# Edge attention of a graph network on one core: two edge columns per step, blocks of 56 rows, harmonics copied to the partitions by DMA

## The chip, the cores and the metric

The kernel is one program on one core of a Trainium2 chip. It computes four graph layers in a row on a graph of 6,250 nodes and 200,000 edges. The metric is the device time of the whole program in microseconds, as the median of several runs.

## The reference, cut to what matters

Edges are sorted by their destination node `dst`. All four layers gather a row for each edge and reduce over the edges of a node; the third one, the one that is changed, is an attention with an outer product in it:

```python
h = jnp.maximum(_layernorm(x), 0.0)
x = x + L0(h, src, dst, ...)            # three rounds of logsumexp over edges
x = x + L1(...)                         # weighted sum over edges, two linear layers
x = x + L2(...)                         # the layer below
x = x + L3(...)                         # three graph attention rounds

# L2: D = 64 features, S = 9 harmonics, H = 8 heads of 16
q   = (h @ Wq)                                   # per node, 128 wide
x_e = h[edge_src_of_edge]                        # [E, 64]
k   = sum_s sh[:, s] * (x_e @ Cqk[:, s, :]) * wk # [E, 128], wk and wv: a small net of edge_attr_64
v   = sum_s sh[:, s] * (x_e @ Cv[:, s, :])  * wv # [E, 128], sh: edge_attr_9
attn  = (q[dst] * k) summed within each head     # [E, 8]
alpha = softmax of attn over the edges of a node
upd   = sum over the edges of a node of alpha * v
out   = batch_norm(h @ W_self + upd @ W_out)
```

## The kernel before, in words

The edges lie as 128 chunks of 1568 edges: partition c of a tile holds chunk c, and a *column* is one edge of each chunk, 128 edges. The function `edges_attention` (L1071) works through the 1568 columns of the attention layer, and all five engines run their own stream of instructions, held together by semaphores.

For every column:

- GpSimd (POOL) issues two indirect DMAs in `gathers` (L566): 128 rows of 512 bytes of `table_hh` (the features of the source node, twice side by side) into `xg`, and 128 rows of `table_q` into `qg`. It works in groups of G = 14 columns: 14 gathers of `xg`, then 14 of `qg`, into one of two buffers. It may refill a buffer when VectorE has finished the last column of the group that was in it (semaphore `left`, L1129). Before each group it copies 14 source and 14 destination indices and does one small addition on `holder` (L1130, L1131, L556).
- SyncE (SP) loads per group the rows of `edge_net` (the per-edge weights wk and wv, computed and stored earlier) into `wg`, and the harmonics, split into three bf16 parts, into `sh` (L1142, L1143). It also stores a finished block of records (L1148).
- TensorE (PE), in `turn`, spreads the harmonics over the partitions with five bf16 matmuls against the 0/1 matrix `pick` (L1184) and transposes the column's `xg` (L1185); both go to PSUM. Later it multiplies the outer product `zt`, 5 pieces of 128 rows, with the fixed tensor `c_w` (L1197), 128 x 256 of output. An f32 matmul appears in the trace as two matmul instructions.
- ScalarE (ACT) copies the transposed features from PSUM to SBUF (L1208).
- VectorE (DVE), in `outer`, multiplies the spread harmonics with the features into `zt`, 640 elements per partition (L1244). After the product it forms k with two multiplies (L1298, L1300), v with one (L1301) and the eight logits with a reduction (L1305), each 128 elements wide.

Softmax and sum over the edges of a node are done as scans along the columns, in *blocks* of T2 = 28 columns. The `tail` of a block is cut into 28 pieces, one of which VectorE does in each column of the following block: 8 running maxima (L1257), the differences for the exponentials (L1261 to L1265), 8 scans for the denominators (L1269), four multiplies of the values with their exponentials (L1274), and 128 scans of the values over 28 elements, 7 or 8 in each of the last 18 columns (L1282). After the last column the tail of the last block runs by itself.

What sets the order: TensorE does `turn(c + 1)` before the product of column c, VectorE does `outer(c + 1)` before the tail piece and the k and v work of column c. `turn` waits for the gathered rows (`filled`) and the edge data (`inputs`) at the first column of each group:

```python
if t == 0:
    pe.wait_ge(filled[b].sem, i * (64 * G) + 32 * G * (u // 2 + 1))
    pe.wait_ge(inputs[b].sem, i * 64 + 32 * (u // 2 + 1))
```

The bf16 parts of the harmonics are made in the layer before this one, in `edges_weighted_sum`: ScalarE loads f32 pieces, VectorE splits them in six steps per block (L986 to L992), ScalarE stores them to `sh_parts`. After the attention, `collect` gathers the last record of each node and joins them, and `attention_layer` then loads `w_out`, `w_self` and the batch norm vectors in a step of its own (L341).

## Time and profile before

| | us |
|---|---|
| median of 3 runs | 20841.49 (20832.76 to 20854.31) |
| the profiled execution, its time | 20849.36 |
| its span | 20847.6 |

| engine | busy us | share of the span |
|---|---|---|
| PE (matmul) | 8315.9 | 40% |
| PEld (weight load) | 5649.3 | 27% |
| DVE | 11597.0 | 56% |
| ACT | 2557.4 | 12% |
| POOL | 14129.7 | 68% |

How to read it: the profile describes one execution by the hardware profiler, so sums are made against its span, 20847.6 us; its own time is 1.8 us above that. The shares are averages over stages that are bound by different engines, so they say little about one stage. The attention stage alone runs from about 9112 us to 14043 us of the span, a quarter of the program. A time in brackets behind a row, as in `[2.1 <-DMA ...]`, is the idle time of the engine just before it and what ended it. A name such as `xg<-table_hh` is output<-input; buffer numbers are left out.

### The profile page before, as it was taken

How to read it: one execution, taken by the hardware profiler on the slowest of the kernel's cores; microseconds unless marked ns; L12 is line 12 of the kernel's file. 1: busy time of each engine (PE TensorE's matmuls, PEld its weight loads, DVE VectorE, ACT ScalarE, POOL GpSimd, SP SyncE). 2: the span in 40 equal slices, each digit the busy share in tenths (PEclk: the TensorE clock that was granted, in tenths of full speed). 3: DMA queues.
4: the chain of work that ended last, by engine and by line, in shares of the span. 5: the costliest groups of instructions: out<-in, count | busy, mean ns of one | idle time of the engine just before them, and what ended most of it. 6: DMA issues, size and time to landing. Idle time of an engine off the chain costs nothing. (4 is left out here: it accounts for less than half of the span.)

```text
span 20847.6 us, 159676 instructions
## 1 busy us (share of the span) xinstructions
PE 8315.9 (40%) x35509; PEld 5649.3 (27%) x35509; DVE 11597.0 (56%) x41329; ACT 2557.4 (12%) x5201; POOL 14129.7 (68%) x15237
## 2 busy tenths in 40 slices
PE   4555345435554000179999999982000100010000
PEld 2322222222222000057777777762000000000000
DVE  6777566656665333358888888883333333333233
ACT  2222222222232000001111111110000000000000
POOL 5777477757774777636666666654777677767776
PEclk6555555555555555569999999995555555555555
DMA  2333233323333222123333333331222222212222
GB/s 89 118 124 115 86 123 116 127 89 118 130 118 100 61 60 64 57 69 112 112 112 112 112 112 112 112 105 28 56 53 56 46 52 56 53 47 54 53 56 56
DMA packets 653462, 1785.93 MB, mean 86 GB/s; under 512 B 321050, under 2 KB 346588, under 8 KB 582748
## 3 DMA queue, kind: packets, MB, share of 16 engines
q1 hardware_dynamic: 151068, 963.90, 12.8%
q0 software_dynamic: 468928, 590.93, 12.5%
q10 hardware_dynamic: 32832, 223.60, 2.6%
q8 instruction: 281, 4.60, 0.1%
q14 instruction: 353, 2.89, 0.1%
HBM read 901.25 MB, written 876.19 MB: 85 GB/s over the span
## 5 line engine op out<-in xcount | busy, mean ns | idle before, releaser
L566 POOL DMA_INDIRECT got<-table,index x6272 | 5986.1, 954 | 1892.4 <-issue 1892.1
L566 POOL DMA_INDIRECT got<-table_a,index x4704 | 4449.4, 946 | 1418.8 <-issue 1418.8
L561 DVE COPY index<-src_i 128x49 int32 x224 | 50.3, 225 | 7141.4 <-DMA got<-table_a,index 3980.9
L1197 PE MATMUL banks<-c_w,zt 128*128 128x256 f32 x15680 | 3798.0, 391 | 86.6 <-DVE zt L1244 86.6
L1197 PEld LDWEIGHTS banks<-c_w,zt 128*128 128x128 f32 x15680 | 3022.8, 201 | 466.6 <-DVE zt L1244 103.3
L483 PE MATMUL banks<-ident,tail_m 128*64 128x128 f32 (+1 forms) x4 | 1.6, 406 | 6241.5 <-PEq L1565 6199.7
L639 PE MATMUL banks<-ea,w 64*128 64x256 f32 (+1 forms) x1600 | 945.5, 692 | 2896.6 <-ACT hid L755 2851.6
L566 POOL DMA_INDIRECT xg<-table_hh,index x1568 | 1503.7, 959 | 523.9 <-issue 523.8
L566 POOL DMA_INDIRECT qg<-table_q,index x1568 | 1534.8, 979 | 477.9 <-issue 477.9
L483 PEld LDWEIGHTS banks<-ident,tail_m 128*64 128x64 f32 (+1 forms) x4 | 0.6, 143 | 6242.4 <-issue 6242.4
L660 PE MATMUL banks<-w,hid 128*128 128x256 f32 x3136 | 1632.2, 675 | 0.0
L1244 DVE TENSOR_TENSOR zt<-banks,xt 128x640 f32<-128x640 f32 x1568 | 1278.0, 817 | 212.9 <-ACT xt L1208 212.3
L1282 DVE TENSOR_TENSOR_SCAN rec<-fall,rec,vv 128x28 f32<-128x28 f32 x7296 | 1395.0, 263 | 0.0
L639 PEld LDWEIGHTS banks<-ea,w 64*128 64x128 f32 x1600 | 393.0, 304 | 3404.7 <-ACT hid L755 2979.9
L1507 DVE TENSOR_TENSOR_SCAN rec<-banks,rec,got 128x49 f32<-128x49 f32 x6144 | 1306.4, 297 | 3.4
L694 DVE TENSOR_TENSOR_SCAN rec<-banks,rec,got 128x49 f32<-128x49 f32 x5664 | 1203.3, 289 | 185.8 <-ACT got L776 185.8
L682 DVE TENSOR_TENSOR_SCAN rec<-banks,rec,got 128x49 f32<-128x49 f32 x6144 | 1303.9, 290 | 0.0
L660 PEld LDWEIGHTS banks<-w,hid 128*128 128x128 f32 x3136 | 917.7, 323 | 479.2 <-issue 341.0
L1208 ACT ACTIVATE xt<-banks 128x128 f32<-128x128 f32 x1568 | 431.3, 277 | 4146.0 <-PE banks L1185 4145.7
L485 PE MATMUL banks<-ident,rec 128*64 128x128 f32 x7 | 2.9, 416 | 2064.2 <-PEq L959 2064.2
L1184 PE MATMUL banks<-sh,pick 27*128 27x128 bf16 x7840 | 711.0, 218 | 226.4 <-DMA qg<-table_q,index 226.4
L1515 ACT ACTIVATE banks<-banks 128x49 f32<-128x49 f32 x96 | 18.8, 196 | 6064.6 <-DVE banks L1502 6064.6
(331 smaller groups left out, 12090.4 us busy)
## 6 DMA issues: line engine op xcount, KB each, us to landing
record<-rec SPq DMA_DIRECT2D x96, 3136.0 KB, 14.2
wg<-edge_net SPq DMA_DIRECT2D x112, 1792.0 KB
record<-rec SPq DMA_DIRECT2D x96, 1617.0 KB, 5.5
edge_net<-net_out ACTq DMA_DIRECT2D x64, 2048.0 KB
record<-rec SPq DMA_DIRECT2D x57, 2016.0 KB
got<-table,index POOLq DMA_INDIRECT x6272, 2.4
got<-table_a,index POOLq DMA_INDIRECT x4704, 2.4
edge_net<-net_out ACTq DMA_DIRECT2D x32, 2176.0 KB
```

The source lines that it names most:

```text
L561: v.tensor_copy(index, src_i[:, bass.ds((i * 2 + b + 2) * T, T)])
L566: nc.gpsimd.indirect_dma_start(where[:, t, :], None, source, bass.IndirectOffsetOnAxis(ap=index[:, t:t + 1], axis=0)).then_inc(filled, 16)
L639: nc.tensor.matmul(hid_bank[:, 0:w * P], w1[:, :], ea[:, c:c + w, :].rearrange("k c e -> k (c e)"), start=True, stop=True).then_inc(net_hi ...
L660: last = nc.tensor.matmul(out_bank[:, k * 2 * O:(k + 1) * 2 * O], hid[g % 2][:, k * P:(k + 1) * P], w2[:, :], start=False, stop=k == w - 1)
L682: last = v.tensor_tensor_scan(now[:, :, f], flags, got[b][:, :, f], past[:, T - 1, f:f + 1], ALU.add, ALU.max)
L694: last = v.tensor_tensor_scan(now[:, :, D + f], fall[:, :, k], got[b][:, :, f], past[:, T - 1, D + f:D + f + 1], ALU.mult, ALU.add)
L1184: nc.tensor.matmul(w[:, k * P:(k + 1) * P], pick[:, k, :, :].rearrange("r a d -> r (a d)"), sh[b][:, t, :], start=True, stop=True)
L1197: last = nc.tensor.matmul(bank[6 + q][:, 0:2 * O], zt[q][:, k, :], c_w[:, k, :], start=k == 0, stop=k == K5 - 1)
L1208: s.activation(xt[c % 2][:, :], wide[c % 2][:, K5 * P:(K5 + 1) * P], ACT.Copy).then_inc(xt_ready.sem, 1)
L1244: v.tensor_tensor(zt[c % 2][:, :, :], wide[c % 2][:, 0:K5 * P].rearrange("p (k e) -> p k e", e=P), along(xt[c % 2][:, :], K5), ALU.mult).t ...
L1282: last = v.tensor_tensor_scan(now[:, :, o], fall[:, :, o // DH], vv[pb][:, :, o], past[:, T2 - 1, o:o + 1], ALU.mult, ALU.add)
L1507: last = v.tensor_tensor_scan(now[:, :, f], fall[:, :], got[b][:, :, f], past[:, T - 1, f:f + 1], ALU.mult, ALU.add)
```

## The change

- **Two columns per step.** TensorE transposes two columns, then does ten f32 matmuls; VectorE works on 1280 elements in `outer` and on 256 in each k, v and head instruction. 784 steps (*pairs*) in place of 1568. The transposed features stay in PSUM and VectorE reads them there; ScalarE's copy is gone.
- **Harmonics by DMA.** The five spreading matmuls, `pick`, `sh_parts` and its three-way split in the layer before are gone. For each pair ScalarE issues two DMAs that read f32 rows of `edge9` from DRAM and repeat them over 64 partitions each: 64 x 5 and 64 x 4 rows of 1 KB. Four buffers, in the room of `h_sb`, are filled four pairs ahead. `h_sb` is loaded again later from `table_hh`.
- **Ring of 28 columns.** `xg`, `qg` and `wg` are one ring of 28 columns in 7 slots of 4 columns. GpSimd and SyncE refill a slot (4 + 4 gathers, one load) when the pair that used it last is done. VectorE copies the indices, 28 at a time.
- **Blocks of 56 rows, in place.** T2 is 56, so there are 28 blocks; v is written into the record itself and scanned there, 9 or 10 scans of 56 elements in each of 14 pairs. The first 6 rows of a block go to `early`, because the record's buffer is still being stored. `kk`, `fall` and the exponentials for the values (`risen`) lie in PSUM.
- **Loads beside the collection.** `w_out`, `w_self`, the vectors and `h_sb` are loaded within `collect` (in this layer only), and TensorE waits for all of them before its selecting matmuls.

The diff, cut to its core:

```diff
-T2 = T * 4 // 7
+T2 = T * 8 // 7
-G = T2 // 2
+RING, QUAD, EARLY = T2 // 2, 4, 6
...
                     @block.sync
                     def _(sp):
                         sp.dma_start(select[:, :], selection[:, :]).then_inc(loaded.sem, 16)
+                        for tile, source in beside:
+                            sp.dma_start(tile, source).then_inc(loaded.sem, 16)
...
-                                link(1, v.tensor_copy(whole, full[:, b, :]))
-                                v.wait_ge(sh_kept.sem, i * 96 + (48 * b + 16))
-                                link(2, v.tensor_copy(part[:, 0, :], whole))
-                                link(3, v.tensor_tensor(whole, whole, part[:, 0, :], ALU.subtract))
...
+                AHEAD = 4
+                PRIMED = 2 * N_SLOTS
+                FIRST_SCAN, SCANS = 9, 14
...
+                xt = [bank[k][:, 0:2 * P] for k in range(2)]
+                product = [bank[2 + k].rearrange("p (c o) -> p c o", o=2 * O) for k in range(2)]
+                kk = [bank[4 + k][:, 0:2 * O].rearrange("p (c o) -> p c o", o=O) for k in range(2)]
+                fall = bank[6][:, 0:T2 * H].rearrange("p (t h) -> p t h", h=H)
+                risen = bank[7][:, 0:T2 * H].rearrange("p (t h) -> p t h", h=H)
...
                         with g.Fori(0, PAIRS2) as i:
-                            for u in range(4):
-                                b = u % 2
-                                g.wait_ge(left[b].sem, i * 2 + (u // 2 + 1))
-                                g.tensor_copy(index[:, b, 0, :], src_i[:, bass.ds((i * 4 + u) * G, G)])
-                                g.tensor_copy(index[:, b, 1, :], dst_i[:, bass.ds((i * 4 + u) * G, G)]).then_inc(pool.sem, 1)
-                                g.wait_ge(pool.sem, i * 4 + (pool.base + u + 1))
-                                hold(g)
-                                gathers(g, index[:, b, 0, :], xg[b], filled[b].sem, table_hh)
-                                gathers(g, index[:, b, 1, :], qg[b], filled[b].sem, table_q)
+                            for n in range(N_QUADS):
+                                k, t0, half = n % N_SLOTS, n * QUAD % RING, n * QUAD // RING % 2
+
+                                g.wait_ge(joined.sem, pairs_joined(i, 2 * (n - N_SLOTS) + 1))
+                                g.sem_inc(opened.sem, 1)
+                                gathers(g, index[:, half, 0, t0:t0 + QUAD], xg[:, t0:t0 + QUAD, :], filled[k].sem, table_hh)
+                                gathers(g, index[:, half, 1, t0:t0 + QUAD], qg[:, t0:t0 + QUAD, :], filled[k].sem, table_q)
...
+                            for n in range(N_QUADS):
+                                load(i, n)
+                                if n == 17:
+                                    store(i * 2, 1, i + 2)
+                            store(i * 2 + 1, 0, i + 2)
...
+                            for c in range(2):
+                                last = nc.tensor.transpose(xt[p % 2][:, c * P:(c + 1) * P], xg[:, (2 * p + c) % RING, :], ident[:, :])
+                            last.then_inc(turned.sem, 1)
...
+                                for c in range(2):
+                                    for k in range(K5):
+                                        K = P if k < 4 else D
+                                        last = nc.tensor.matmul(product[p % 2][:, c, :], zt[p % 2][0:K, k, c * P:(c + 1) * P], c_w[0:K, k, :],
+                                                                start=k == 0, stop=k == K5 - 1)
...
+                        def harmonics(first, k):
+
+                            for a0, count in ((0, K5), (1, K5 - 1)):
+                                s.dma_start(sh[k][a0 * D:(a0 + 1) * D, 0:count, :].rearrange("p k (t e) -> p k t e", e=P),
+                                            a["edge9"][a0::2, bass.ds(first, 2), :].unsqueeze(0).to_broadcast([D, count, 2, P])).then_inc(sh_here[k].sem, 16)
...
+                                s.wait_ge(z_ready.sem, done(i, p))
+                                harmonics(i * C + 2 * (p + AHEAD), p % AHEAD)
...
+                            v.wait_ge(turned.sem, done(i, p))
+                            v.wait_ge(products.sem, done(i, p - 2))
+                            v.wait_ge(sh_here[p % AHEAD].sem, i * (32 * CP // AHEAD) + 32 * (p // AHEAD + 1))
+                            v.tensor_tensor(zt[p % 2][:, :, :], sh[p % AHEAD], along(xt[p % 2], K5), ALU.mult).then_inc(z_ready.sem, 1)
...
+                                if t == EARLY:
+
+                                    v.wait_ge(kept[b].sem, i * 16 + 16 * (b + 1))
+                                to = early[b][:, t:t + 2, :] if t < EARLY else rec[b][:, t:t + 2, 0:O]
+                                v.tensor_tensor(to, product[q][:, :, O:2 * O], wg[:, slot:slot + 2, O:2 * O], ALU.mult)
```

How the instructions stand on TensorE in the column loop: one column before, one pair after. `pick` is the spreading matrix, `ident` the identity of a transpose, `c_w` the fixed tensor. x5 stands for five matmuls of the program. Before:

```order
L1182 REGISTER_ALU
L1184 MATMUL banks<-sh_1,pick 128x128 x5
L1185 MATMUL banks<-ident,xg_1 128x128
L1194 REGISTER_ALU
L1197 MATMUL banks<-c_w,zt_1 128x256 x5
```

After:

```order
L1146 REGISTER_ALU
L1148 MATMUL banks<-ident,xg 128x128 x2
L1157 REGISTER_ALU
L1158 REGISTER_ALU
L1162 MATMUL banks<-c_w,zt_1 128x256 x10
```

Twice the transposes and products stand in one step, and the spreading matmuls are gone.

The same on VectorE, in a column (then a pair) whose tail piece is scans of the values. `rec_5` is the record, `wg` and `qg` the loaded rows, `hc` the room in which the repeated harmonics lie, `banks` PSUM. Before:

```order
L1244 TENSOR_TENSOR zt_1<-banks,xt_1 128x640
L1282 SCALAR_TENSOR_TENSOR rec_5<-fall,rec_5,vv_1 128x28 x7
L1298 TENSOR_TENSOR kk_1<-banks,wg_1 128x128
L1299 REGISTER_ALU
L1300 TENSOR_TENSOR kk_1<-kk_1,qg_1 128x128
L1301 TENSOR_TENSOR vv_1<-banks,wg_1 128x128
L1304 REGISTER_ALU
L1305 TENSOR_REDUCE logit_1<-kk_1 128x8
```

After:

```order
L1216 TENSOR_TENSOR zt_1<-hc,banks 128x1280
L1221 REGISTER_ALU
L1222 TENSOR_REDUCE logit_1<-banks 128x16
L1257 SCALAR_TENSOR_TENSOR rec_5<-banks,rec_5 128x56 x9
L1279 TENSOR_TENSOR banks<-banks,wg 128x256
L1284 TENSOR_TENSOR rec_5<-banks,wg 128x2x128
L1285 REGISTER_ALU
L1286 TENSOR_TENSOR banks<-banks,qg 128x256
```

The head reduction has moved behind the outer product of the next pair, each instruction is twice as wide, and one scan of 56 elements takes the place of two of 28.

## Rows read from the trace of the kernel before

**Rows 1.** Busy time by stretch: attention, then DMA share and GB/s (last two columns).
```profile
9118.00:14043.00 4925.00, 4574.40 (x25088) 3496.27 (x25088) 4360.64 (x16561) 499.08 (x1710) 3096.01 (x3469) 0.96 0.34 111
```

**Rows 2.** Groups by line, attention stage: busy us, mean ns | idle before.
```profile
L566 POOL DMA_INDIRECT qg<-table_q,index x1554 | 1521.6, 979 | 473.6 <-issue 473.6
L566 POOL DMA_INDIRECT xg<-table_hh,index x1549 | 1485.6, 959 | 518.3 <-issue 518.3
```

**Rows 3.** Who waited for whom, attention stage: us, times, longest.
```profile
POOL index L1130 <- DVE vv L1301: 732.1, 110, 12.1
PE banks L1184 <- DMA qg<-table_q,index: 186.7, 83, 3.7
```

**Rows 4.** Timeline of one column: start, us, instruction [idle before].
```profile
9601.87 0.45 PE L1184 MATMUL banks<-sh,pick 27*128 27x128 bf16 x5
9602.25 0.33 PE L1185 MATMUL banks<-ident,xg 128*128 128x128 f32 x1
...
9603.01 0.28 DVE L1305 TENSOR_REDUCE logit<-kk 128x8 f32<-128x128 f32 x1
9603.21 0.82 DVE L1244 TENSOR_TENSOR zt<-banks,xt 128x640 f32<-128x640 f32 x1
9603.94 1.08 DVE L1274 TENSOR_TENSOR vv<-vv,logit 128x896 f32<-128x896 f32 x1
9604.02 1.81 POOL L566 DMA_INDIRECT xg<-table_hh,index  x1 [0.30 <-issue]
9604.67 0.45 PE L1184 MATMUL banks<-sh,pick 27*128 27x128 bf16 x5
```

**Rows 5.** Timeline at a change of group: TensorE.
```profile
13914.97 0.43 PE L1184 MATMUL banks<-sh,pick 27*128 27x128 bf16 x5 [2.11 <-DMA qg<-table_q,index]
...
13915.60 3.89 PE L1197 MATMUL banks<-c_w,zt 128*128 128x256 f32 x10
...
13919.97 2.32 PE L1197 MATMUL banks<-c_w,zt 128*128 128x256 f32 x10
```

**Rows 6.** Timeline of the stage's start: memset, first and 28th gather, first matmul.
```profile
9112.88 3.04 DVE L1228 MEMSET vv<- 128x3584 f32 x1 [31.62 <-PEq L337]
...
9118.25 1.01 POOL L566 DMA_INDIRECT xg<-table_hh,index  x1 [0.30 <-issue]
...
9152.03 0.95 POOL L566 DMA_INDIRECT qg<-table_q,index  x1 [0.30 <-issue]
...
9154.69 0.70 PE L1184 MATMUL banks<-sh,pick 27*128 27x128 bf16 x5 [39.70 <-DMA qg<-table_q,index]
```

**Rows 7.** Timeline of the stage's end on VectorE: last column, last tail, next stage.
```profile
14004.08 0.27 DVE L1305 TENSOR_REDUCE logit<-kk 128x8 f32<-128x128 f32 x1
...
14013.43 22.80 DVE L1282 TENSOR_TENSOR_SCAN rec<-fall,rec,vv 128x28 f32<-128x28 f32 x128
14042.94 0.23 DVE L1381 COPY last_rec<-rec 128x144 f32<-128x144 f32 x1 [6.71 <-PEq L1116]
```

**Rows 8.** Timeline, layer before: 64 scans of 49 elements.
```profile
8734.65 13.58 DVE L1002 TENSOR_TENSOR_SCAN rec<-banks,rec,got 128x49 f32<-128x49 f32 x64
```

**Rows 9.** Groups by line, the layer before, 6800 to 8700 us.
```profile
L566 POOL DMA_INDIRECT got<-table,index x1521 | 1435.5, 944 | 458.8 <-issue 458.8
```

**Rows 10.** Busy time by stretch, short ones; last: DMA share, GB/s.
```profile
9090.00:9095.00 5.00, 0.00 (x0) 0.00 (x0) 0.00 (x0) 0.00 (x0) 0.00 (x0) 0.50 0.96 217
9125.00:9130.00 5.00, 0.00 (x0) 0.00 (x0) 0.00 (x0) 0.00 (x0) 3.78 (x5) 0.50 1.02 386
32.00:34.00 2.00, 0.00 (x0) 0.00 (x0) 0.00 (x0) 0.00 (x0) 0.00 (x0) 1.00 0.31 73
```

**Rows 11.** Timeline: a load of 512 small rows; loads after the collection.
```profile
9107.45 0.37 SPq L341 DMA_DIRECT2D c_w<-in_L_gnn_Cqk_s  x1
...
14121.46 0.34 SPq L341 DMA_DIRECT2D w_out<-in_L_gnn_W_out  x1
...
14126.38 1.94 PE L408 MATMUL banks<-ident,collected 128*128 128x128 f32 x8 [57.23 <-PEq L337]
```

More of the change, by code:

```diff
@@ L444, in linear, with collect @@
                 vec.base += n
[L446 removed]
+        def collect(width, tail_max, tail_sums, pieces, chain, carried, collected, record, at_last, join, beside=()):
             vec_steps, act_steps, join_vector, join_scalar = join
@@ L1150, in ahead @@
-                        def ahead(i, b, more):
-                            for u in range(2 * more):
-                                load(i * 4 + (2 * b + 2 + u), u, i * 2 + (b + 2))
-                            store(i * 2 + b, 1 - b, i + 2)
-                        start_count(sp, kept)
-                        load(0, 0, 1)
-                        load(1, 1, 1)
-                        with sp.Fori(0, PAIRS2 - 1) as i:
-                            ahead(i, 0, 1)
-                            ahead(i, 1, 1)
@@ L1162, in _, with load, store @@
-                        ahead(PAIRS2 - 1, 0, 1)
-                        ahead(PAIRS2 - 1, 1, 0)
+                        def load(i, n):
+                            t0 = n * QUAD % RING
+                            sp.wait_ge(joined.sem, pairs_joined(i, 2 * (n - N_SLOTS) + 1))
+                            sp.dma_start(wg[:, t0:t0 + QUAD, :], edges(edge_net)[:, bass.ds(i * C + n * QUAD, QUAD), :]).then_inc(inputs[n % N_SLOTS].sem, 16)
+                        def store(block_before, b, ready):
+                            sp.wait_ge(tails[b].sem, ready)
+                            sp.dma_start(edges(record144)[:, bass.ds(block_before * T2, T2), :], rec[b][:, :, :]).then_inc(kept[b].sem, 16)
@@ new lines, in exponentials @@
+                        def exponentials(p):
+                            s.activation(fall, fall, ACT.Exp)
+                            s.activation(risen, p[:, :, :], ACT.Exp)
+                            s.activation(p[:, :, :], p[:, :, :], ACT.Exp).then_inc(tail_a.sem, 1)
+                        for k in range(AHEAD):
+                            harmonics(2 * k, k)
+                        with s.Fori(0, PAIRS2) as i:
+                            for p in range(CP):
+                                b, u = p // TP, p % TP
+                                s.wait_ge(z_ready.sem, done(i, p))
+                                harmonics(i * C + 2 * (p + AHEAD), p % AHEAD)
+                                if u == 2:
@@ L1223, in _ @@
-                        s.activation(logit[1][:, :, :], logit[1][:, :, :], ACT.Exp).then_inc(tail_a.sem, 1)
+                        exponentials(logit[1])
+                        for k in range(AHEAD):
+                            s.wait_ge(sh_here[k].sem, 32 * (PAIRS2 * CP // AHEAD + 1))
                     @block.vector
                     def _(v):
-                        v.memset(vv[1][:, :, :], 0.0)
+                        for k in range(AHEAD):
+                            v.memset(sh[k][D:P, K5 - 1, :], 0.0)
@@ L1247, in tail @@
-                        def tail(n, pb, t, before, free, columns):
+                        v.memset(rec[1][:, :, :], 0.0).then_inc(tails[1].sem, 1)
+                        v.tensor_copy(index[:, 0, 0, :], src_i[:, 0:RING])
+                        v.tensor_copy(index[:, 0, 1, :], dst_i[:, 0:RING])
+                        for k in range(2):
+                            v.memset(primed[:, k:1 + k], 0.0).then_inc(z_ready.sem, 1)
+                        for k in range(PRIMED):
+                            v.memset(primed[:, PRIMED + k:PRIMED + k + 1], 0.0).then_inc(joined.sem, 1)
@@ L1310, in join_softmax @@
+                            heads(i, CP - 1)
+                        for u in range(TP):
+                            tail(2 * PAIRS2, 1, u, PAIRS2 + 1, PAIRS2 * CP + PRIMED)
         def join_softmax(top, collected, carried, heads, width, own=None):
```

252 lines of the change are left out of this document (92 added, 160 removed).

## The prediction

> **What bounds the kernel now.** I read the stretches first, to find the stage, then its groups by line, the waits, the order of time within a column, at a change of group and at both ends, and last the DMA shares.
>
> The attention stage lasts 4925 us, and in it no engine is simply full: PE is busy for 4574 us, DVE for 4361, POOL for 3096, with the DMA engines at 0.34 [rows 1]. A column takes 2.80 us where nothing is late: from one spread to the next, 9601.87 to 9604.67 [rows 4]. 1568 of them would be 4390 us. From the first gather to the last logits it is 4886 us [rows 6, 7]. The waits show where the rest goes. POOL waits 732 us in 110 pieces until VectorE has left a buffer, and PE waits 187 us in 83 pieces for gathers, 2.2 us each [rows 3]. So the groups of 14 form a loop: the buffer is left, 28 gathers are issued one after the other, the last one lands 2.7 us later (9152.03 to 9154.69, [rows 6]), and the first column of that group can start. 28 gathers at the stage's average of 1.289 us (busy and idle of both groups, 3999 us over 3103, [rows 2]) are 36.1 us, with landing and index copies about 39.5, and they have to fit between the end of one group and the start of the next but one, about 13 columns or 37 us. They do not quite. Each miss also costs clock: after a stall of 2.11 us the ten matmul instructions of a product take 3.89 us, later again 2.32, so 1.6 us more [rows 5]. The bound is POOL's gathers in a loop with too little buffer, PE right behind it.
>
> **The change, part by part.**
>
> *Gathers.* 3136 of them, as before. In the layer before, POOL does nothing but gather, at (1435.5 + 458.8) / 1521 = 1.245 us each, everything between included [rows 9]. In the attention stage it is 1.289. The extra has a visible cause: the gather issued at 9604.02 took 1.81 us and ended 0.8 us after the multiply that began at 9603.94 and reads `vv` and `logit`, both in SBUF, had ended [rows 4]. The change puts `kk`, `fall` and `risen` into PSUM, so nearly every VectorE instruction keeps one SBUF input at most. Left are eight scans and a few differences per block; I allow 20 us for them. The two ends are 3136 x 1.245 = 3904 us and 3136 x 1.289 = 4042 us. I take the lower, 3904 + 20, since the delayed gather stands next to an instruction of the kind that goes away.
> The Trainium skill (SBUF — State Buffer, "SBUF: two separate sides") says that VectorE instructions with two SBUF inputs and GpSimd lock one shared port pair for a whole instruction each. By it the sum is 3924; without it 4042. Rows 4 agree with it.
>
> *Ring.* A slot is refilled as soon as its last pair is done, up to 28 columns ahead, so POOL's 732 us of waiting go, as long as PE and DVE are faster than the gathers. POOL sets the pace then, 4 x 1.245 = 4.98 us a pair. The wait and the increment before each slot (392) I cost at nothing: in rows 9 such waits lie within the 1.245.
>
> *TensorE.* The spreads take 0.38 us of a column (9601.87 to 9602.25, [rows 4]). What is left is 2.42 us, 4.84 for a pair. The product whose stationary piece has 64 rows in place of 128 I cost the same. 4.84 lies under 4.98, by 3%: if gathers were free, PE would be next, and gain only 110 us more.
>
> *VectorE.* 640 elements take 0.73 us from start to start, 128 elements 0.20 [rows 4]; that is 0.068 us plus 1.035 ns an element. So 1280 elements take 1.39 us, 256 take 0.33, and there are four of these: 2.71 us a pair. A scan of 28 elements takes 22.80 / 128 = 0.178 us [rows 7], one of 49 takes 13.58 / 64 = 0.212 [rows 8], so one of 56 takes 0.223. A block has 144 scans, 32.1 us; multiplying 7168 values adds 7.7, differences and copies about 2. That is 42 us per 28 pairs, 1.5 a pair, together 4.2. In the 14 pairs with 9 or 10 scans it is 2.71 + 2.04 = 4.75. Under 4.98 as well, and the index copies that it takes over (four small ones per 28 pairs) are less than 0.1 us a pair. This relief does not show in the time; it is needed so that VectorE does not become the bound.
>
> *Harmonics.* Per pair 576 rows of 1 KB, 590 KB in two DMAs. The old traffic is 0.34 of 4925 us over 784 pairs, 2.1 us of all DMA engines per pair [rows 1]. Rows of 256 bytes move at 217 GB/s at a share of 0.96, rows of 14 KB at 386 at 1.02 [rows 10], so the repeats take 1.6 to 2.6 us; I take 2.0, between them. The sum is 4.1 us of 4.98, with ends 3.7 and 4.7: covered by the gathers, at a DMA share of about 0.8. They are issued four pairs ahead, 20 us. The longest thing that can come between is a record of 4.1 MB (128 x 56 x 576 bytes), 11 us at 386 GB/s. Issuing costs ACT about 0.4 us per DMA, as a load of 512 rows cost SP 0.37 [rows 11], and ACT has nothing else left but exponentials. Behind SP's store, the loads of `wg` wait for up to seven pairs, but they are due seven slots ahead.
>
> *Clock.* I allow one stall of the kind of rows 5 per record store: 28 x 1.6 = 45 us.
>
> *Ends.* Before the first gather stand VectorE's memsets; 8064 elements of `rec` at 3.04 / 3584 us are 6.8 us in place of 3.0, and more copies and small ones [rows 6]: first gather at about 9124 in place of 9118. After the last gather 2.7 us to land and two pairs of work, 12 us. The last tail then runs alone: 42 us, before 32 (14004.35 to 14036.2, [rows 7]). Its record drained in 6.7 us; twice the bytes take about 11.
>
> *Elsewhere.* The splitting in the layer before stands beside gathers that run without a gap [rows 9], so its removal gives nothing; if those gathers were faster, VectorE would follow. The loads beside the collection save the 4.9 us from 14121.5 to 14126.4 [rows 11]; the reload of `h_sb`, 7 us at 217 GB/s, delays the matmuls there, but the joins wait for 49 gathers of some 61 us.
>
> **Sum.** The stage's last event: 9124 + 3924 + 45 + 2.7 + 12 + 42 + 11 = 13161 us, in place of 14042.9: 882 less. With 5 more, 887. From the profiled execution's 20849.4 us that is 19962; the median of the runs shown lies 8 us under that execution. I predict 19,960 us.
>
> **Rivals.**
>
> 1. *The gathers stay at 1.289 us.* For it: some of the slow ones may be slowed by DMA traffic, which doubles. Against: rows 4. 138 us more, less the 20 allowed: about 20,080.
>
> 2. *The stalls stay, with another cause.* TensorE, VectorE and gathers are within 5% of each other, DMA at 0.8 or more, and a harmonic that lands late stops both engines. A stall of 2.25 us with its 1.6 us of slow clock in every 14 columns, as now, is 112 x 3.85 = 431 us, less the 45: about 20,350; every second one, 20,150. For it: the DMA time's upper end, 4.7 us. The Trainium skill (SBUF — State Buffer, "Door 1: The DMA port swizzle") says that 64 partitions reach 8 of 16 ports, at most 218 GB/s; by that figure the estimate of the repeats is 2.7 us and the DMA sum 4.8, just under the pace. No row here shows a load to 64 partitions alone. Against: the ring and the lead of four pairs.
>
> 3. *Repeated reads are slow, and the kernel is slower.* The only loads that repeat one DRAM row over partitions ran at 73 GB/s [rows 10]. If that were a ceiling, a pair would take 590 KB / 73 = 8.1 us, the DMA would be the bound, and the time 784 x (8.1 - 4.98) = 2,450 us more, about 22,400. It decides from 6.1 us a pair, that is below 97 GB/s. Against: the share was only 0.31 at 73 GB/s, so 235 GB/s of a full share, no worse than plain rows of 256 bytes; it was issue, not reading, that held them back.
>
> 4. *No change*, by a mix of 2 and 3 that eats just the gain.
>
> **How the numbers follow.** Forecast 0.62; rival 1 0.17; rival 2 0.13; rival 3 0.06; rival 4 0.02. A measurement of this kernel tells 0.2% (42 us) from no change. Faster: 0.92; within 0.2%: 0.02; slower: 0.06. The low end of the range is the sum without the 20 and 45 us allowed and the last 10 of ends, 19,890; the high end takes in rival 1, half the stalls of rival 2, and both together, 20,080 + 190 = 20,270.
>
> **What would show it.** Right: POOL's wait for a free slot all but gone in the stage; gathers at a mean busy of about 945 ns, without those of 1.8 us; a pair every 5.0 us; PE busy for over 90% with small gaps that end by gathers of `xg` or `qg`; DMA share near 0.8 with no wait for the harmonics; the stage's end near 13,160 us. Wrong: VectorE's outer product waiting for `hc<-in_edge`; POOL waiting for `joined`, which would make PE or VectorE the bound; a granted clock well under 0.95; an average gather of 1.29 us.

## The result, and the profile after

The changed kernel takes **20344.49 us** (median of 4 runs, 20328.15 to 20350.76), the kernel before 20837.12 us beside it: a ratio of 0.9761, with a 95% interval from 0.9744 to 0.9778. It is faster by 2.4%, and 4.2% had been forecast. The time lies 385 us above the forecast and 74 us above the top of its range. The profiled execution took 20328.15 us, its span is 20326.4 us. One of the four runs of e6, further down, took 25,076.57 us, and its ratio leaves that run out.

The attention stage, from its first gather on, by busy time (the row that answers to [rows 1]; engines in the order PE, PEld, DVE, ACT, POOL, then granted clock, DMA share, GB/s):

```profile
9120.00:13460.00 4340.00, 4192.30 (x17244) 2888.62 (x17245) 3408.11 (x8312) 59.21 (x98) 2958.94 (x3131) 0.97 0.92 229
```

PE is now busy for 96.6% of it. POOL, which was to set the pace, is busy for 68% (63% in [rows 1]). The groups by line (9160 to 13400 us; busy us, mean ns | idle before) say what PE does, and the waits in the same stretch (us in total, times, longest) who waits:

```profile
L1162 PE MATMUL banks<-c_w,zt 128*128 128x256 f32 x12286 | 3025.6, 390 | 97.1 <-DVE zt L1216 97.1
L569 POOL DMA_INDIRECT qg<-table_q,index x1551 | 1468.1, 947 | 472.7 <-issue 470.6 <-DVE logit L1222 2.1
L569 POOL DMA_INDIRECT xg<-table_hh,index x1548 | 1460.7, 944 | 839.8 <-issue 438.3 <-DVE logit L1222 401.5
L1216 DVE TENSOR_TENSOR zt<-hc,banks 128x1280 f32<-128x1280 f32 x768 | 1134.0, 1478 | 110.2 <-issue 107.9 <-DMA hc<-in_edge 2.1
L1162 PE MATMUL banks<-c_w,zt 64*128 64x256 f32 x3070 | 1075.4, 431 | 0.0
```

```profile
DVE banks L1279 <- PE banks L1162: 682.6, 629, 3.5
...
POOL xg L569 <- DVE logit L1222: 401.5, 253, 17.0
DVE zt L1216 <- issue: 107.9, 13, 8.6
PE banks L1162 <- DVE zt L1216: 97.1, 13, 8.1
```

POOL still waits 401.5 us for a free slot, so it is ahead and not the bound. Its gathers are as short as forecast (944 and 947 ns, against 959 and 979 in [rows 2]). In 629 of the 768 pairs of this stretch VectorE waits for the product. And the group of 64-row matmuls is a surprise: a product with half the rows is *longer*, 431 against 390 ns (by ends that the profile models).

Two pairs on TensorE (start, us), then its weight loads inside one:

```profile
10004.42 0.44 PE L1148 MATMUL banks<-ident,xg 128*128 128x128 f32 x2
10004.69 5.07 PE L1162 MATMUL banks<-c_w,zt 128*128 128x256 f32 x20
10009.69 0.44 PE L1148 MATMUL banks<-ident,xg 128*128 128x128 f32 x2
10009.96 5.07 PE L1162 MATMUL banks<-c_w,zt 128*128 128x256 f32 x20
```

```profile
10001.24 0.30 PEld L1162 LDWEIGHTS banks<-c_w,zt 64*128 64x128 f32 x2 [0.33 <-issue]
10001.86 1.59 PEld L1162 LDWEIGHTS banks<-c_w,zt 128*128 128x128 f32 x8 [0.33 <-issue]
10003.79 0.29 PEld L1162 LDWEIGHTS banks<-c_w,zt 64*128 64x128 f32 x2 [0.33 <-issue]
10004.41 0.20 PEld L1148 LDWEIGHTS banks<-ident,xg 128*128 128x128 f32 x2 [0.33 <-issue]
```

A pair takes 5.27 us, 0.43 more than the 4.84 of the forecast, with not a gap in PE. But the weight loads pause 0.33 us each time that the number of rows changes, from 128 to 64 or back, four times in a pair, and for no releaser.

The other loss stands at the end of each turn of the loop. VectorE there, and TensorE (between the two ends of the same stretch):

```profile
9741.10 0.43 DVE L1279 TENSOR_TENSOR banks<-banks,wg 128x256 f32<-128x256 f32 x1 [3.54 <-PE banks L1162]
...
9751.03 2.88 DVE L1216 TENSOR_TENSOR zt<-hc,banks 128x1280 f32<-128x1280 f32 x2 [8.38 <-issue]
...
9762.27 0.43 DVE L1279 TENSOR_TENSOR banks<-banks,wg 128x256 f32<-128x256 f32 x1
```

```profile
9744.24 1.11 PE L1148 MATMUL banks<-ident,xg 128*128 128x128 f32 x4 [3.18 <-issue]
9752.65 9.26 PE L1162 MATMUL banks<-c_w,zt 128*128 128x256 f32 x20 [7.30 <-DVE zt L1216]
```

From VectorE's first step on one pair's product to the same step on the next pair's it is 21.17 us here in place of 5.27 (the expectations below take the loss from this one place: 15.9 us), and the first product afterwards runs at the lower clock, 9.26 us in place of 5.07. Read over twelve turns (the outer products at 9421.3 and 13141.0 us), a turn of 56 pairs takes 310.0 us. 56 pairs of 5.27 are 295.1, so 14.9 us are lost at each end. The profile puts VectorE's 8.38 us down to "issue", to nothing that it shows; the transposes that its outer product reads had ended at 9745.35, 5.7 us before it began.

The ends of the stage (rows that answer to [rows 6, 7]):

```profile
9105.59 6.78 DVE L1203 MEMSET rec<- 128x8064 f32 x1 [1.63 <-issue]
...
9113.37 0.94 POOL L569 DMA_INDIRECT xg<-table_hh,index  x1 [308.23 <-DVE primed L1209]
...
9129.00 1.11 PE L1148 MATMUL banks<-ident,xg 128*128 128x128 f32 x4 [25.77 <-DMA qg<-table_q,index]
...
13462.40 0.42 DVE L1222 TENSOR_REDUCE logit<-banks 128x16 f32<-128x256 f32 x1
...
13478.06 28.91 DVE L1257 TENSOR_TENSOR_SCAN rec<-banks,rec 128x56 f32<-128x56 f32 x128
13518.48 0.23 DVE L1362 COPY last_rec<-rec 128x144 f32<-128x144 f32 x1 [11.51 <-PEq L1098]
```

From first gather to last logits it is 4349.4 us in place of 4886.1.

### The profile page after: what moved, and what is told of

Same layout as the page of the kernel before. It is cut to its first block and busy times, and to the rows that moved or that the text cites. A ratio compares the mean times of both kernels' runs of the same rounds, so it can differ in the third digit from the quotient of the medians.

```text
span 20326.4 us, 131370 instructions
## 1 busy us (share of the span) xinstructions
PE 7929.8 (39%) x27665; PEld 5036.6 (25%) x27665; DVE 10574.8 (52%) x33058; ACT 2118.4 (10%) x3589; POOL 13983.6 (69%) x14897
## 5 line engine op out<-in xcount | busy, mean ns | idle before, releaser
L1162 PE MATMUL banks<-c_w,zt 128*128 128x256 f32 (+1 forms) x15680 | 4025.2, 398 | 98.6 <-DVE zt L1216 98.6
L564 DVE COPY index<-src_i 128x49 int32 x224 | 47.5, 212 | 7288.3 <-DMA got<-table_a,index 3992.8
L1162 PEld LDWEIGHTS banks<-c_w,zt 128*128 128x128 f32 (+1 forms) x15680 | 2752.7, 191 | 1146.9 <-issue 897.5
L569 POOL DMA_INDIRECT qg<-table_q,index x1568 | 1484.1, 946 | 477.9 <-issue 475.8
L1216 DVE TENSOR_TENSOR zt<-hc,banks 128x1280 f32<-128x1280 f32 x784 | 1157.6, 1478 | 127.3 <-issue 107.9
L1257 DVE TENSOR_TENSOR_SCAN rec<-banks,rec 128x56 f32<-128x56 f32 x3712 | 874.9, 314 | 0.0
L477 POOL DMA_INDIRECT collected<-record,last_i x392 | 387.1, 988 | 529.1 <-SPq L466 292.6
L1279 DVE TENSOR_TENSOR banks<-banks,wg 128x256 f32<-128x256 f32 x784 | 341.7, 436 | 711.0 <-PE banks L1162 703.8
## 6 DMA issues: line engine op xcount, KB each, us to landing
record<-rec SPq DMA_DIRECT2D x29, 4032.0 KB, 14.9
```

Source lines behind the costliest of these rows:

```text
L477: nc.gpsimd.indirect_dma_start(collected[:, j, :], None, record, bass.IndirectOffsetOnAxis(ap=at_last[:, j:j + 1], axis=0)).then_inc(recor ...
L564: v.tensor_copy(index, src_i[:, bass.ds((i * 2 + b + 2) * T, T)])
L569: nc.gpsimd.indirect_dma_start(where[:, t, :], None, source, bass.IndirectOffsetOnAxis(ap=index[:, t:t + 1], axis=0)).then_inc(filled, 16)
L1162: last = nc.tensor.matmul(product[p % 2][:, c, :], zt[p % 2][0:K, k, c * P:(c + 1) * P], c_w[0:K, k, :], start=k == 0, stop=k == K5 - 1)
L1216: v.tensor_tensor(zt[p % 2][:, :, :], sh[p % AHEAD], along(xt[p % 2], K5), ALU.mult).then_inc(z_ready.sem, 1)
L1257: last = v.tensor_tensor_scan(now[:, :, o], fall[:, :, o // DH], now[:, :, o], past[:, T2 - 1, o:o + 1], ALU.mult, ALU.add)
```

## The experiments

Two causes were to be told apart, each with its rivals. **A:** TensorE sets the pair, by its changes of rows. **B:** something makes the turn's end long: late harmonics (B1, because of the record's long packets; B3, because of the bytes queued), or the loop's own restart (B2). Ratios are to the kernel before, run on the same chip, so they compare better from row to row than the times do. An interval is about 0.0016 to each side, 33 us. "Turn" is 56 pairs, read from the timeline as above.

| kernel | time us | ratio (95%) | turn us |
|---|---|---|---|
| the change | 20344.49 | 0.9761 (0.9744–0.9778) | 310.0 |
| e1_full_rows | 20079.14 | 0.9621 (0.9605–0.9637) | 289.2 |
| e2_adjacent | 20118.21 | 0.9639 (0.9623–0.9655) | 292.2 |
| e3_small_store | 20318.34 | 0.9734 (0.9718–0.9750) | 307.7 |
| e4_few_harmonics | 20273.89 | 0.9714 (0.9698–0.9731) | 303.7 |
| e5_full_few | 19965.27 | 0.9561 (0.9545–0.9577) | 280.2 |
| e6_full_small | 19986.38 | 0.9564 (0.9545–0.9583) | 283.2 |
| e8_full_spread | 20066.27 | 0.9606 (0.9590–0.9622) | 287.9 |
| e9_small_kk_sbuf | 19965.25 | 0.9574 (0.9558–0.9590) | 282.9 |
| e10_spread_early | 19937.16 | 0.9564 (0.9548–0.9580) | 280.4 |
| e11_small_side | 19958.48 | 0.9572 (0.9556–0.9588) | 282.5 |
| e12_eight_changes | 21878.36 (one run) | – | – |
| e13_spread_side | 19919.20 | 0.9548 (0.9535–0.9561) | 280.4 |

e4 and e5 leave out seven of the nine harmonics, and e12 leaves out half the rows of four products of a pair. e7, e5 with three intermediates back in SBUF, found no room there and has no time.

**e1: full rows.** The fifth product of a column multiplies 64 rows of zeros besides.

```diff
-                                        K = P if k < 4 else D
+                                        K = P
+                        v.memset(c_w[D:P, 4, :], 0.0)
```

> Every product of the change takes 128 rows: the fifth one of a column multiplies 64 rows of zeros besides (those rows of c_w are set to zero, those of the harmonics are already). No 64-row weight load is left. Theory A (TensorE sets the pace of the pair, and each change between a 64-row and a 128-row weight load costs it about 0.1 us, four changes to a pair): the pair falls from 5.27 us to 4.85-5.0 us (784 pairs, 200 to 330 us), the 0.33 us gaps of the weight load queue go, and the time falls to 20,010-20,140 us. Rival A1 (TensorE is only busy because it waits inside its matmuls for what the DMA engines bring, their busy share being 0.85 to 1.05): the pair stays at 5.2-5.3 us, the time within 30 us of the change's 20,344. Rival A2 (the narrower fifth product saves time, as it has fewer rows): 20,350-20,450 us.

1.4% faster than the change, about 290 us by the ratios, by doing *more* arithmetic. Theory A holds, A1 and A2 fall. But something new comes up, the wait for the harmonics (all waits by DVE's outer product for them, in the stage):

```profile
DVE zt L1217 <- DMA hc<-in_edge: 266.4, 66, 13.8
```

The change had 2.1 us of it (in both, what is late at a turn's end can stand under "issue"). The median pair is 4.75 us, less than the 4.85 to 5.0 expected, yet a turn takes 289.2: the gain is partly given back in pairs of 13 to 19 us, in the middle of a turn as well, right behind the record's store.

**e2: two changes of rows in place of four.**

```diff
-                                    for k in range(K5):
+                                    for k in ((0, 1, 2, 3, 4), (4, 0, 1, 2, 3))[c]:
```

> The 64-row product of the second column is put first, right behind that of the first column: the same matmuls, but two changes between 64-row and 128-row weight loads to a pair in place of four. Theory A (the changes cost, not the rows): about half of what the full rows give, the pair 5.27 to 5.05-5.12 us, the time 20,190-20,260 us. If the 64-row matmul itself is slow and not the change: no difference from the change, 20,344 within 30 us.

The same 64-row matmuls in another order are worth 1.2%, about 250 us. TensorE, start to start:

```profile
9505.15 0.38 PE L1148 MATMUL banks<-ident,xg 128*128 128x128 f32 x2
9505.37 4.87 PE L1162 MATMUL banks<-c_w,zt 128*128 128x256 f32 x20
9510.08 0.38 PE L1148 MATMUL banks<-ident,xg 128*128 128x128 f32 x2
```

4.93 us a pair, below the 5.05 to 5.12 expected, and the time lies 72 us below its range: a change costs more than the 0.1 us I had put down. Half the changes take off half of the pair's loss (0.34 of 0.73 us, by e5's pair below), but most of the time that e1 gains, since e1 gives part of its gain back to late harmonics and to the gathers.

**e12: eight changes.** The other side of the dose.

```diff
-                                        K = P if k < 4 else D
+                                        K = P if k % 2 == 0 else D
```

> The change with another pattern of rows: the second and the fourth product of each column take 64 rows (the lower halves of these two blocks are left out), the fifth 128 (zeros in the added half). A pair then has eight changes between 64-row and 128-row products in place of four, with four 64-row products in place of two. Theory A (each change costs 0.12-0.15 us: 20 matmuls took 4.58 us without a change, 4.87 with two, 5.07 with four): 20 matmuls take 5.5-5.7 us, the pair 5.7-5.9 us, the time 20,680-20,880 us. Rival (64-row products cost by themselves, 0.12-0.25 us each): 5.3-5.6 us for 20 as well, but growing by products and not by changes, which e2 spoke against; if products with fewer rows saved time, under 5.27 us.

```profile
10000.09 6.05 PE L1162 MATMUL banks<-c_w,zt 128*128 128x256 f32 x20
10005.98 0.38 PE L1148 MATMUL banks<-ident,xg 128*128 128x128 f32 x2
10006.20 6.05 PE L1162 MATMUL banks<-c_w,zt 128*128 128x256 f32 x20
10012.09 0.38 PE L1148 MATMUL banks<-ident,xg 128*128 128x128 f32 x2
```

6.11 us a pair, and no change at all takes 4.54 (e5, below). So 0, 2, 4 and 8 changes give 4.54, 4.93, 5.27 and 6.11 us: 0.20, 0.18 and 0.20 us for each. By the number of 64-row products (0, 2, 2, 4) they would not lie on a line, since e2 and the change have the same two. The starts, matmul by matmul, show the place: neighbours with equal rows start 0.216 us apart, two 64-row ones in e2 as well; at each change among the products the step before it takes 0.31 us and the step behind it 0.32. My 5.7 to 5.9 came from the lengths of the 20 matmuls, whose modelled ends hide part of the step; starts should be compared. Of the 1,534 us over the change, the pair is 659 (0.84 x 784). The other 875 go with the clock, told under hardware; my expected time, 1,000 to 1,200 us lower, had no term for it.

**e3 and e4: the turn's end in the change itself.** e3 stores the record in seven DMAs; e4 loads one harmonic to each half of the partitions and leaves out the rest.

```diff
+                            for r in range(7):
+                                sp.dma_start(edges(record144)[:, bass.ds(block_before * T2 + r * (T2 // 7), T2 // 7), :],
+                                             rec[b][:, r * (T2 // 7):(r + 1) * (T2 // 7), :]).then_inc(kept[b].sem, 16)
```

> The record of a block is stored in seven DMAs of 8 rows (packets of 4,608 bytes) in place of one with packets of 32,256 bytes. Theory B1 (at the end of each turn of the loop the record's long packets keep the DMA engines from the harmonics' 1,024-byte packets, and the product waits for them): the 15.9 us lost at each of 13 turns shrinks to 5-10 us, the time falls by 60-150 us to 20,190-20,290 us. Rival B2 (the instructions behind the loop's branch come late, or the weights behind the store do): the stall stays at 14-18 us and the time within 30 us of 20,344.

```diff
-                            for a0, count in ((0, K5), (1, K5 - 1)):
+                            for a0, count in ((0, 1), (1, 1)):
```

> Left out: of the nine harmonics only one to each half of the partitions is loaded for every pair, the others are constant, so the DMA packets of the harmonics fall from 1,152 to 256 for a pair. Theory A (TensorE sets the pair): the pair outside the ends of the loop's turns stays at 5.2-5.3 us. If the harmonics' DMAs set it: 4.9-5.0 us, and the time falls by over 200 us. Theory B1 (the stall at the end of each turn is late harmonics): the 15.9 us shrink to under 6 us, together 20,180-20,270 us. Rival B2 (instructions late): stall and time as they are, 20,344 within 30 us.

(The packet count in that text is twice too high: it is 576 rows of 1 KB that become 128.) e3's turn is 2.3 us shorter, 32 us over the whole; the intervals of the two ratios overlap. B1 is a small part of the 14.9 us. e4's turn is 6.3 us shorter, its pair is 5.27 as in the change, so the DMA engines don't set it. What is left at the turn's end, 8.6 us, is above B1's "under 6", and I put it down to B2; the record's store is still in it. TensorE in e4:

```profile
9745.67 0.65 PE L1148 MATMUL banks<-ident,xg 128*128 128x128 f32 x4 [2.10 <-issue]
9749.66 9.25 PE L1162 MATMUL banks<-c_w,zt 128*128 128x256 f32 x20 [3.34 <-DVE zt L1216]
```

The transposes and the outer product of a turn's first pair are not issued before the last pair's products are done, since the code runs one pair ahead only inside a turn. This empties the pipeline of engines, and the product behind it runs at the lower clock: 9.25 - 5.07 = 4.2 of the 8.6 us. How much of the remaining 4.4 is the emptied pipeline and how much the branch itself was not tried apart.

**e5: full rows and few harmonics.** What binds, once TensorE is free?

> Full rows as in e1 and the few harmonics of e4 together (left out: the loading of seven of the nine harmonics). Known so far: with full rows alone the product waited 266 us in 66 places for the DMAs of the harmonics, in the middle of a turn behind the record's store too. Theory A2 (with TensorE's changes of rows gone, the harmonics' DMAs bind, and behind them the gathers of GpSimd at 4.94-4.98 us for a pair): the waits for harmonics go, a turn of 56 pairs falls from 289 to 278-284 us, the time from 20,079 by 100 to 170 us to 19,910-19,980 us, and GpSimd waits only at the ends of turns. Rival (TensorE's own pace of 4.5-4.6 us binds and GpSimd catches up): under 19,850 us. Rival (the harmonics cost nothing once landed and the stalls are of another kind): within 30 us of e1.

TensorE alone, then the same stretch of two kernels by busy time (first e5, then e10 below, which loads all harmonics):

```profile
9604.07 0.38 PE L1148 MATMUL banks<-ident,xg 128*128 128x128 f32 x2
9604.29 4.48 PE L1162 MATMUL banks<-c_w,zt 128*128 128x256 f32 x20
9608.60 0.38 PE L1148 MATMUL banks<-ident,xg 128*128 128x128 f32 x2
...
9622.22 0.38 PE L1148 MATMUL banks<-ident,xg 128*128 128x128 f32 x2
```

```profile
9700.00:10540.00 840.00, 797.23 (x3696) 680.18 (x3696) 717.36 (x1782) 12.69 (x21) 635.20 (x673) 0.97 0.54 162
```

```profile
9700.00:10540.00 840.00, 790.57 (x3698) 674.59 (x3698) 719.82 (x1782) 12.69 (x21) 635.82 (x671) 0.98 1.06 253
```

The four pairs from 9604.07 to 9622.22 take 4.54 us each, the commonest value in e5 (the median is 4.75; the pairs of 4.75 lose 0.21 us at the transposes, not among the products). A turn is 280.2 us, which is 5.00 us a pair or four gathers at 1.25, and POOL waits 11.6 us for slots in the whole stage, against 401.5. **This is the pace of the forecast, 4.98 us.** Gathers are the bound only when both of the other causes are gone.

**e6, e8, e10: the record's store beside full rows.** e6 is e1 with e3's seven DMAs. e8 spreads four DMAs behind the weights' loads of quads 18 to 21 (and 4 to 7 of the next turn); e10 spreads seven, begun one load earlier:

```diff
+                                for r in {17: (0, 1), 18: (2, 3), 19: (4, 5), 20: (6,)}.get(n, ()):
+                                    store(i * 2, 1, i + 2, r)
```

> Full rows as in e1, and the record stored in seven DMAs of 4,608-byte packets as in e3. If the long packets of the record are what makes the harmonics late (theory B1): the 15-17 us pairs in the middle and at the end of each turn shrink by half, the time by 80-150 us to 19,930-20,000 us. If it is the bytes in the DMA queues and not the size of the packets (theory B3): 0 to 50 us faster than e1, 20,030-20,080 us.

> Full rows as in e1, and each record is stored in four DMAs of 14 rows (packets of 8,064 bytes), each behind one of four consecutive loads of the weights, that of the loop's end in the next turn, so that SyncE doesn't stand before the store with the next loads behind it. Theory B3 (the burst of the record and of the weights' loads held up behind it is what makes the harmonics late): the long pairs in the middle and at the end of the turns shrink, the time falls by 80-180 us under e1's, to 19,900-20,000 us, and below e6's. Rival B2 (instructions and the drained pipeline at a turn's end, and harmonics late whatever the store does): 0 to 40 us under e1's.

> e8's plan mended: the record goes in seven DMAs of 8 rows (packets of 4,608 bytes), two behind each of the weights' loads and begun one load earlier, so that VectorE doesn't wait for the record's buffer (164 us in 27 places in e8). If the burst of the whole record besides the packets' size still delays harmonics in e6 (212 us waited in 89 places there): these waits fall under 80 us and the time is 10 to 45 us under e6's, down to what the gathers allow (e5 had 280.2 us for a turn, e6 283.4). If GpSimd binds and hides these waits: within 10 us of e6's. If VectorE waits for the record again: above e6's.

e6 gives another 0.57%, 120 us, against 56 by the ratios and 26 by the times that the same edit gave the change: where TensorE bound, the harmonics had 5.27 us a pair and seldom came late in the middle of a turn. e8 gave only 31 us, within the error, since my plan made a wait of its own:

```profile
DVE rec L1298 <- DMA record<-rec: 156.6, 26, 9.6
```

Its last quarter is issued when VectorE is two pairs from the buffer. e10 mends it. This wait is gone, VectorE's wait for harmonics falls from 212 us (e6) to 85 (9160 to 13200 us), and the turn is 280.4 us, e5's, with all harmonics loaded. Its ratio is e6's to the last digit, 0.9564, though a turn that is 2.8 us shorter speaks for some 39 us; the intervals allow both. So packets (e1 to e6) and queued bytes (e6 to e10) both have a part in the late harmonics, and with both mended the gathers hide what is left.

**e9: one intermediate back in SBUF** (`kk`, beside e6; there was no room for `fall` and `risen`).

```diff
-                kk = [bank[4 + k][:, 0:2 * O].rearrange("p (c o) -> p c o", o=O) for k in range(2)]
+                kk = [kk_s[k][:, :].rearrange("p (c o) -> p c o", o=O) for k in range(2)]
```

> e6 (full rows, record in seven DMAs) with the pair's intermediate kk in SBUF in place of PSUM; fall and risen stay in PSUM. In e6 GpSimd's gathers start 1.247 us apart and bind the pair at 4.99 us. Theory P (my prediction's: the gathers are shorter than before's 1.289 us because VectorE's intermediates left SBUF): they take 1.26-1.28 us from start to start, the time is 40 to 100 us over e6's. Rival: the gathers stay at 1.247 us and the time within 25 us of e6's; then their shortening has another cause.

The gathers of e6 and of e9:

```profile
L569 POOL DMA_INDIRECT qg<-table_q,index x1530 | 1449.5, 947 | 466.2 <-issue 448.9 <-DVE logit L1225 17.4
```

```profile
L569 POOL DMA_INDIRECT qg<-table_q,index x1524 | 1455.5, 955 | 464.5 <-issue 455.9 <-DVE logit L1226 8.5
```

8 ns more each, a third of the step from 969 (mean of [rows 2]) to 946; the twelve kernels that leave `kk` in PSUM lie between 945 and 949 (mean of both groups), e9 at 955. The direction is the theory's; the time, 21 us under e6's by the times and 21 over by the ratios, is the rival's, since POOL's wait for slots shrinks (37 to 9 us) by as much as the gathers grow. What the other two intermediates do stays open.

**e11 and e13: the loads beside the collection.**

```diff
-                            sp.dma_start(tile, source).then_inc(loaded.sem, 16)
+                            sp.dma_start(tile, source).then_inc(at_side.sem, 16)
...
-                        pe.wait_ge(loaded.sem, loaded.base + 16 * (1 + len(beside)))
+                        pe.wait_ge(loaded.sem, loaded.base + 16)
```

> e6, and the loads beside the collection of the layer (h_sb, w_out, w_self, vecs) count on a semaphore of their own, so that TensorE's carried products wait for the selection alone. In the change TensorE waited 17.0 us there for the last of them and the stretch from the copy of last_rec to the first product of linear grew from 83.4 to 89.4 us in place of shrinking by 5. Theory: it falls to 70-80 us, the whole by 8-18 us. Rival (these loads delay the collection's gathers by their traffic): the stretch stays at 87-90 us.

TensorE's selecting matmuls (the "carried products"), in the change and in e11:

```profile
13541.63 0.58 PE L500 MATMUL banks<-chain,select 128*128 128x144 f32 x1 [17.01 <-DMA vecs<-in_L_gnn_beta]
```

```profile
13175.71 13.76 PE L503 MATMUL banks<-chain,select 128*128 128x144 f32 x98 [5.91 <-DMA select<-selection]
```

The stretch from `last_rec` to the first product of `linear` is 80.0 us, against 89.1 in e6: 9 us, as expected at the low end, though too little for the time to tell.

> All that helped together: full rows (e1), the record in seven DMAs between the weights' loads (e10), the side loads on their own semaphore (e11). e10 took 280.1 us for a turn of 56 pairs, as e5 did without most harmonics, and both are 56 times four gathers at 1.25 us; so the gathers bind and nothing more can come from the products or the stores. Theory: a turn of 280 us, the ratio to the kernel before 0.955-0.9565 and the time by 5 to 12 us under e10's (the collection's stretch 80 us in place of 89). Rival: the two edits touch the same queue (SyncE's) and the gain of one is lost, within 5 us of e10.

e13 is **0.9548** of the kernel before, and 0.978 of the change: the lowest of all, 18 us under e10 by the times and 33 by the ratios, which the intervals don't tell apart. A turn of 280.4 us is the gathers' own.

## Why the prediction was wrong, by its steps

The stage's last event came at 13518.5 us, forecast 13161: 357 us later. They divide like this (5.005 is the forecast's own pace, 3924 / 784).

- **TensorE, the step that failed.** "The product whose stationary piece has 64 rows in place of 128 I cost the same." By itself it costs the same (0.216 us from one such matmul to the next, e2); the *changes* to it and back had no term, and they cost. Four at 0.18 to 0.20 us bring a pair without changes, 4.54 us, to 5.27. That is above the gathers' 5.00, so PE took POOL's place as the bound: 784 x (5.27 - 5.005) = 208 us. A row of the kernel before had it to be read, at a change from 128 rows to the 27 of the spreads:

```profile
9491.48 0.28 PEld L1184 LDWEIGHTS banks<-sh,pick 27*128 27x128 bf16 x5 [0.33 <-issue]
```

  I took off the spreads, left what they cost their neighbours in the 4.84, 0.30 us over the 4.54 of a pair without changes, and added nothing for the four new changes, 0.73. The Trainium skill (TensorEngine Tiling (Array Packing), "Key Properties") says that a change of tiling mode drains TensorE. Whether a 64-row piece beside 128-row ones is such a change is my reading; the trace fits it, with 0.33 us without a weight load at each of the four.
- **Clock and turn's ends: a term mis-sized.** "I allow one stall of the kind of rows 5 per record store: 28 x 1.6 = 45 us." There were 13 stalls of 14.9 us, 194 us: 149 more. Of the 14.9, e4 puts 6.3 down to the harmonics' traffic (2.3 go when the record's packets are short, e3), the lower clock takes 4.2, and 4.4 stay open between the emptied pipeline and the branch.
- **DMA: a term mis-sized.** Forecast: harmonics 2.0 us of a pair (1.6 to 2.6), all together 4.1, a share of 0.8. The queue that carries the harmonics took this much of 16 engines between 9700 and 10540 us in the change:

```profile
q10 hardware_dynamic: 91580, 88.87, 47.5%
q1 hardware_dynamic: 11963, 65.19, 23.6%
q0 software_dynamic: 19303, 39.58, 20.6%
```

  At 310.0 / 56 = 5.54 us a pair that is 2.63 for the harmonics, the upper end, and 2.45 for the rest in place of 2.1: 5.1 us together. Under TensorE's 5.27 this cost nothing inside a turn. At the gathers' pace the share is 1.06 (e10), and this term would have been next: e1, with TensorE's changes gone, has a turn 9 us over e5's, some 120 us in all, which would still have lain inside the range. In 47.5% of 840 us 88.87 MB moved, 223 GB/s at a full share. The Trainium skill (SBUF — State Buffer, "Door 1: The DMA port swizzle") gives at most 218 for loads to 64 partitions. The queue's rate is 2% above that, with two such loads, one to each half, under way for a pair and other queues beside it.
- **Right:** the gathers (1.25 us, 5.00 us a pair, seen in e5, e10 and e13; their rival, 1.289, fell; that the intermediates in PSUM make them short is shown for a third of the step, by e9); the ring, which lets POOL run ahead; the memset (6.78 us), the start of the stage (the first gather came 5 us earlier than before in place of 6 later because the stages ahead ended 11 us earlier, the load of [rows 11] at 9096.58, which in the experiments' traces moves between 9101 and 9122); the scans (28.91 / 128 = 0.226 us for 0.223); tail and drain together 55.7 us for 53.
- **Elsewhere: wrong sign.** The loads beside the collection were to save 5 us. The stretch grew from 83.4 to 89.4 us. I looked at the joins; TensorE's selecting matmuls wait for *all* of these loads, 17.01 us, by one shared semaphore, and the joins come behind them; e11 takes that wait off.
- **The rivals.** Rival 2 had the time within 6 us (20,350), and half of its mechanism: harmonics do come late, but only at turns' ends, and stalls are 194 us of its 431. Rivals 3 and 4 fell: repeated rows read at full speed. No rival had TensorE as the bound by its own work, though I had put it only 3% under the gathers. Two engines that close should have been a rival with a price, and the range would have reached further up.

Sum: 208 + 149 are 357; the smaller differences, first gather 11 earlier, 9 more between the first gather and the last logits and 3 in tail and drain, cancel out. With 11 for the collection it is 368, and the profiled execution lies 366 us above the forecast of 19,962.

## What to carry to other kernels

Count the changes of row number between neighbouring matmuls. Where a narrow one stands among full ones, fill it with zeros or put narrow ones side by side: here half the rows cost 0.7 us a pair more than full ones. When a new bound is forecast a few per cent above the next engine, price that engine's work to a tenth of a microsecond, or carry it as a rival. And where one engine is relieved, ask what lead the others live on: the long packets of the record's store cost 2.3 us a turn while TensorE was slow, and e6 won about 6 a turn with the shorter packets when TensorE was fast.

## What was not expected of the hardware

- A change between 64-row and 128-row stationary pieces costs TensorE 0.18 to 0.20 us, at the granted clock of 1.0 (2.4 GHz), in 0, 2, 4 and 8 changes a pair, in both directions. Matmuls of equal rows are not slower with 64 rows than with 128, nor faster: 0.216 us. At the lower level the pause in the weight loads is 0.65 us in place of 0.33 (the change, 9756 to 9762 us).
- e12 lost the clock for long. At a turn's end TensorE was idle for 11 of 20 us, and in the change for 10.5. Then it worked without a gap in both, and in e12 the granted clock stayed at the lower level (1.2 GHz) for some 90 us (up to about 9605), where the change had it back after one product, 9.3 us. By stretch:

```profile
9500.00:9520.00 20.00, 9.05 (x20) 4.39 (x18) 6.34 (x15) 0.00 (x0) 8.85 (x10) 0.54 0.77 177
9520.00:9560.00 40.00, 40.00 (x80) 20.01 (x79) 12.75 (x25) 2.75 (x4) 7.55 (x8) 0.50 0.27 71
9560.00:9600.00 40.00, 40.00 (x78) 20.16 (x78) 16.12 (x28) 0.00 (x0) 15.09 (x16) 0.50 0.44 112
9600.00:9640.00 40.00, 40.00 (x138) 21.41 (x137) 29.43 (x76) 0.00 (x0) 21.63 (x23) 0.95 0.63 154
```

  So it went at all 13 turns' ends of e12's one execution: the lower level lasted 31 to 294 us, 2,140 us together, and in the change 10 to 17 us, 202 together. The stage as a whole:

```profile
9160.00:14900.00 5740.00, 5608.83 (x16760) 2947.47 (x16758) 3309.36 (x8059) 56.44 (x94) 2899.82 (x3070) 0.81 0.65 168
```

  Half of the 1,938 us of difference is 969 us, about the 875 that the pairs leave over. The two kernels differ in the pattern of rows; what in it keeps the clock down, no run took apart.
- Short packets beside long ones come late: with the record in packets of 32,256 bytes the harmonics' packets of 1 KB made VectorE wait 266 us (e1), with 4,608 bytes 212 (e6), with the store spread as well 85 (e10). The Trainium skill (DMA: Bandwidth & Descriptors, "Queues, rings and completion order") says that a DMA engine takes its queues in turn, a whole packet from each. The waits of e1 and e6 go that way; no run shows the order itself.
